# Expert layers of a routed feed-forward network: two pairs of experts per stage, inputs loaded two pairs at a time

### What does this kernel compute?

```python
x = x + xattn(layernorm(x), ctx, ctx, w_q, w_k, w_v, w_o, b_o)   # 16 heads, alibi bias
xf = layernorm(x)
logits = xf @ gate_w + gate_b
top_l, top_i = top_k(logits, 3); gates = softmax(top_l)
pos = place of each (token, k) in its expert's list; valid = pos < 64
buf = zeros(64, 64, 128).at[expert, pos].set(xf[token])
h = gelu(einsum('ecd,edh->ech', buf, w1) + b1)                    # 128 -> 512
y = einsum('ech,ehd->ecd', h, w2) + b2                            # 512 -> 128
out = x + sum over k of gate_k * y[expert_k, pos_k]
```

### What was edited?

Each step of the pipeline now takes two pairs through each stage, one after the other, so that there are 16 + 3 steps instead of 32 + 3. The inputs of two pairs come with one DMA, the input and output rings hold 16 pairs (8 loads of two), and the input ring lies in `values` instead of `vstage`. A double slot is loaded anew once both stores of the pairs that used it have landed. The tiles between the stages keep two buffers each.

```diff
+TWOS = PAIRS // 2
...
-        x_in = [stg.take(D + 1) for _ in range(XRING)]
-        y_out = [stg.take(D) for _ in range(XRING)]
+
+        x_two = [val[:, i * 2 * (D + 1):(i + 1) * 2 * (D + 1)] for i in range(XRING)]
+        x_in = [x_two[i // 2][:, i % 2 * (D + 1):(i % 2 + 1) * (D + 1)] for i in range(2 * XRING)]
+        y_out = [stg.take(D) for _ in range(2 * XRING)]
...
         def pipeline(stages):
-            for n in range(PAIRS + 3):
+
+            for n in range(TWOS + 3):
                 for lag, stage in stages:
-                    if 0 <= n - lag < PAIRS:
-                        stage(n - lag)
+                    if 0 <= n - lag < TWOS:
+                        for p in (2 * (n - lag), 2 * (n - lag) + 1):
+                            stage(p)
...
-                def load_x(p):
-                    sp.dma_start(x_in[p % XRING], x_slots_d[p * P:(p + 1) * P, :]).then_inc(s_xin[p % XRING], 16)
-
-                for p in range(XRING):
-                    load_x(p)
+                def load_x(b):
+                    sp.dma_start(x_two[b % XRING].rearrange("p (n d) -> p n d", n=2),
+                                 x_slots_d[2 * b * P:2 * (b + 1) * P, :].rearrange("(n p) d -> p n d", p=P)
+                                 ).then_inc(s_xin[b % XRING], 16)
+
+                for b in range(XRING):
+                    load_x(b)
                 for n in range(PAIRS):
                     if n + WRING < PAIRS:
                         sp.wait_ge(s_y, n + 1)
                         load_w(sp, n + WRING, *w_slots[n % WRING])
-                    if n and n - 1 + XRING < PAIRS:
-                        sp.wait_ge(s_yst[(n - 1) % XRING], 16 * ((n - 1) // XRING + 1))
-                        load_x(n - 1 + XRING)
+                    b = n // 2 - 1
+                    if n % 2 and b >= 0 and b + XRING < TWOS:
+                        sp.wait_ge(s_yst[b % XRING], 32 * (b // XRING + 1))
+                        load_x(b + XRING)
...
                 def copy_y(p):
                     dve.wait_ge(s_y_ps, p + 1)
-                    if p >= XRING:
-                        dve.wait_ge(s_yst[p % XRING], 16 * (p // XRING))
-                    dve.tensor_copy(y_out[p % XRING], bank(6 + p % 2, D)).then_inc(s_y, 1)
+                    if p >= 2 * XRING:
+                        dve.wait_ge(s_yst[p // 2 % XRING], 32 * (p // 2 // XRING))
+                    dve.tensor_copy(y_out[p % (2 * XRING)], bank(6 + p % 2, D)).then_inc(s_y, 1)
...
                 def x_transpose(p):
-                    pe.wait_ge(s_xin[p % XRING], 16 * (p // XRING + 1))
+                    pe.wait_ge(s_xin[p // 2 % XRING], 16 * (p // 2 // XRING + 1))
                     if p >= 2:
                         pe.wait_ge(s_xT, p - 1)
-                    pe.transpose(bank(p % 2, P), x_in[p % XRING][:, 0:D], ident[:]).then_inc(s_xT_ps, 1)
+                    pe.transpose(bank(p % 2, P), x_in[p % (2 * XRING)][:, 0:D], ident[:]).then_inc(s_xT_ps, 1)
```

More of the change, by code:

```diff
@@ L859, in _ @@
                         load_w(sp, n + WRING, *w_slots[n % WRING])
-                    if n and n - 1 + XRING < PAIRS:
-                        sp.wait_ge(s_yst[(n - 1) % XRING], 16 * ((n - 1) // XRING + 1))
-                        load_x(n - 1 + XRING)
+                    b = n // 2 - 1
+                    if n % 2 and b >= 0 and b + XRING < TWOS:
+                        sp.wait_ge(s_yst[b % XRING], 32 * (b // XRING + 1))
+                        load_x(b + XRING)
                 for i in range(XRING):
-                    sp.wait_ge(s_yst[i], 16 * (PAIRS // XRING))
+                    sp.wait_ge(s_yst[i], 32 * (TWOS // XRING))
                 for i in range(TILES // 2):
@@ L894, in _ @@
                         out=y_tokens_d,
-                        out_offset=bass.IndirectOffsetOnAxis(ap=x_in[p % XRING][:, D:D + 1].bitcast(U32), axis=0),
-                        in_=y_out[p % XRING], in_offset=None,
-                        bounds_check=SQ * TOPK - 1, oob_is_err=False).then_inc(s_yst[p % XRING], 16)
+                        out_offset=bass.IndirectOffsetOnAxis(ap=x_in[p % (2 * XRING)][:, D:D + 1].bitcast(U32), axis=0),
+                        in_=y_out[p % (2 * XRING)], in_offset=None,
+                        bounds_check=SQ * TOPK - 1, oob_is_err=False).then_inc(s_yst[p // 2 % XRING], 16)
             @block.scalar
```

### Where does the old version spend its time?

The page is one execution under the profiler, slowest core; times in us unless marked ns, Lnnn a source line. Parts: engine busy times, 40 slices in busy tenths (PEclk is TensorE's granted clock), DMA queues, the critical chain, the costliest instruction groups (busy, mean ns, idle before and its releaser), DMA issues. The chain is left out here.

```text
span 1372.2 us, 26538 instructions
## 1 busy us (share of the span) xinstructions
PE 1257.6 (92%) x11035; PEld 529.4 (39%) x11036; DVE 1097.6 (80%) x1171; ACT 976.3 (71%) x1789; POOL 100.4 (7%) x102
## 2 busy tenths in 40 slices
PE   3698999999999999999999999999999999733995
PEld 1255433333333333333333333333333334321553
DVE  7578999999999999999999999999999960251444
ACT  1112888888888888888888888888888889611432
POOL 5020000000000000000000000000000000024332
PEclk9655999999999999999999999999999999955998
DMA  5275015000010101000000000000000000331982
GB/s 164 47 280 138 32 46 158 35 26 34 22 36 20 40 19 40 20 36 24 33 27 29 28 29 28 31 25 35 22 37 23 11 2 1 109 121 47 352 307 71
DMA packets 39376, 88.60 MB, mean 65 GB/s; under 512 B 4450, under 2 KB 14358, under 8 KB 37344
## 3 DMA queue, kind: packets, MB, share of 16 engines
q1 hardware_dynamic: 35976, 79.92, 16.8%
q0 software_dynamic: 3280, 6.99, 2.0%
HBM read 70.28 MB, written 17.03 MB: 64 GB/s over the span
## 5 line engine op out<-in xcount | busy, mean ns | idle before, releaser
L553 DVE TENSOR_REDUCE chunk_max<-psum 128x2 f32<-128x988 f32 x832 | 981.7, 1186 | 84.0 <-PE psum L681 57.4
L485 ACT ACTIVATE probs<-psum 128x512 f32<-128x512 f32 x1632 | 883.4, 596 | 142.9 <-PE psum L699 117.2
L714 PE MATMUL psum<-probs,vstage 128*32 128x256 f32 x6528 | 530.3, 391 | 5.5 <-POOL vstage L452 4.9
L699 PE MATMUL psum<-queries,keys 64*128 64x512 f32 x1632 | 423.7, 498 | 2.9 <-ACT queries L497 1.8
L681 PE MATMUL psum<-keys,queries 64*128 64x494 f32 x1664 | 353.9, 412 | 17.5 <-DMA queries<-qc_d 14.3
L699 PEld LDWEIGHTS psum<-queries,keys 64*128 64x128 f32 x1632 | 165.7, 184 | 341.2 <-ACT probs L485 299.3
L714 PEld LDWEIGHTS psum<-probs,vstage 128*32 128x32 f32 x6528 | 131.8, 108 | 286.9 <-ACT probs L485 265.3
L681 PEld LDWEIGHTS psum<-keys,queries 64*128 64x128 f32 x1664 | 170.5, 193 | 44.8 <-issue 19.6
L452 POOL COPY vstage<-values 128x816 f32<-128x816 f32 x16 | 14.9, 935 | 948.9 <-PE psum L714 923.9
L923 ACT ACTIVATE vstage<-psum 128x512 f32<-128x512 f32 x32 | 19.1, 597 | 77.8 <-PE psum L1116 77.8
L1029 DVE TENSOR_TENSOR vstage<-psum,b_t 128x512 f32<-128x512 f32 x32 | 22.1, 692 | 44.5 <-PE psum L1126 44.5
(11 more groups left out here) (125 smaller groups left out, 399.6 us busy)
## 6 DMA issues: line engine op xcount, KB each, us to landing
w_late<-in_w SPq DMA_DIRECT2D x34, 512.0 KB, 6.9
w_pre<-in_w SPq DMA_DIRECT2D x30, 512.0 KB, 7.4
keys<-k_d SPq DMA_DIRECT2D x60, 128.0 KB
keys<-k_d SPq DMA_DIRECT2D x60, 120.0 KB
keys<-k_d SPq DMA_DIRECT2D x60, 96.0 KB
k_d<-probs SPq DMA_DIRECT2D x2, 2048.0 KB, 11.6
keys<-k_d SPq DMA_DIRECT2D x60, 64.0 KB
k_d<-vstage SPq DMA_DIRECT2D x2, 1216.0 KB, 13.3
```

The costliest lines, as they stand in the source:

```text
L485: act.activation(p_slot(u, kt, h), bank(4 + ring_score(u, kt, h) % SBANKS), ACT.Exp).then_inc(s_exp, 1)
L553: dve.tensor_reduce(chunk_max[:, o:o + 2], src[:, :, 0:AW], AX.X, ALU.max).then_inc(s_a_free, 1)
L699: pe.matmul(bank(ring_bank(ring_score(u, kt, h))), keys[u % 2][r, kt * P:(kt + 1) * P], queries[u % 3][r, :], start=True, stop=True).then_ ...
L714: m = pe.matmul(bank(7)[g * 32:(g + 1) * 32, q], staged[:, u % 2, kt, h, :], p_slot(u, kt, h)[:, q], start=(n == 0), stop=(half == 1 and k ...
```

### How fast was the old version?

| what | value |
|---|---|
| time, median of 3 runs | 1373.45 us (1370.61 to 1374.06) |
| the profiled execution: time, span | 1373.99 us, 1372.2 us |
| first TensorE work of the expert pipeline | 1256.42 us |
| last second layer of the pipeline starts | 1354.85 us |
| granted TensorE clock, 1196 to 1254 / 1254 to 1266 / 1266 to 1353 us | 0.50 / 0.62 / 1.00 |
| TensorE busy, 1266 to 1284, 1284 to 1301, 1301 to 1315, 1315 to 1333 us | 18.00 of 18, 17.00 of 17, 12.75 of 14, 18.00 of 18 |
| DMA share in the same four stretches | 0.94, 1.01, 1.04, 0.92 |

### What was predicted before the run?

The prediction took TensorE to set the time, at 2.97 us per one-pair step. From 1373.45 us it took 1.3 for the late input and 4 for alternations, added 0.3 for the first load: about 1368 us, range 1362 to 1373.5.

### Faster or slower?

New time over old: 0.9936, so faster.

The changed kernel took 1363.92 us (median of 6 runs, 1362.14 to 1367.02) against 1373.41 us for the kernel before in the same rounds: a ratio of 0.9936, 95% interval 0.9917 to 0.9955. The profiled execution took 1363.42 us with a span of 1361.6 us, 10.6 us less than before.

The account below looks back on a forecast made before the run.

Parts of the forecast that it names:

- TensorE sets the time, and grouping removes no wait on another engine: Expert pipeline: a one-pair step is 2.97 us of TensorE stages without waits; copies, bias and GELU fit well inside it.
- The saving lies in the alternation between the two forms: TensorE's stream: grouping removes 64 switches between 128*64 and 128*128 stages; 7.0 us if the whole 0.11 us belongs there.
- 0.06 us for each alternation, about 4 us in all: TensorE's stages: 0.06 us taken for each of the 64 switches between 128*64 and 128*128 removed, about 4 us.
- The ceiling of 0.11 us: First layer: the part of its time that doesn't scale with the clock, 2 x 1.01 - 1.91 = 0.11 us, assuming half clock.
- One input transpose waited for its load before; the deeper input ring takes that away, 1.3 us: TensorE's loads idled 1.49 us once for a late input, against some 0.15 usual; 16 pairs on hand save 1.3 us.
- The larger first input load costs 0.3 us: Pipeline's start: the first input load, now larger, may cost 0.3 us.
- Weights stay in time, though the steps are faster: Weight loads: asked for 12 pairs ahead; a slightly too slow DMA loses only a few microseconds over 20 loads.
- The way to a slower kernel that was named, a stall on the DMA engines: Faster steps overtax DMA, weights or stores come late: some 6 us net lost, 1379 us; slower given 0.05.
- The last stores stay as they are: Pipeline's end: the last stores and the final sums stay, with no gain or loss counted.

### Why was the prediction right in its direction and short in its size?

The main cause of the gain is that TensorE pays about 0.16 us each time its work goes from instructions on 128*64 of the array (the two layers) to instructions on 128*128 (the two transposes) or back, and that grouping two pairs takes away about half of these alternations: the traces have 123 of them before and 59 after, 64 fewer. Two pairs now take 5.30 us where twice one pair took 5.94: four alternations fewer, 0.16 us each; 64 of them are 10.2 us. With one pair per step and the same loads, but the two transposes put next to each other and the two layers next to each other, there are as few alternations per pair, and the kernel took 1365.25 us at a ratio of 0.9936 to the kernel before, the gain of the change itself. With two pairs per step and every alternation of a step kept, the kernel took 1372.25 us (one execution), and two pairs took 5.95 us.

Point by point:

- **TensorE sets the time, and grouping removes no wait on another engine.** Right. TensorE was busy in all of the steady part after, and before in all but the 1.3 us of one late input, and two pairs per step without fewer alternations left every stage as long as it had been.
- **The saving lies in the alternation between the two forms.** Right. The prediction had left open whether the fixed cost belongs to the alternation or to each stage call. With both transposes made as plain matmuls in 64-column halves, so that only one form is left, the layers fell from 1.01 and 1.02 us to 0.86 and 0.87, though a pair still went through four stages; with two pairs grouped in that form the step was 5.81 us against 2 x 2.89, so nothing was left to save. With plain matmuls over the full width, where the forms alternate and no transpose is left, the layers took 1.01 and 1.02 us again. The Trainium skill, "TensorEngine Tiling (Array Packing)", Key Properties, says that a change of the tiling mode, unlike a change of tile, drains TensorE. These runs agree in where the cost falls: 0.15 us less on either layer once its neighbours have its form. That TensorE runs empty there, they don't show by itself.
- **0.06 us for each alternation, about 4 us in all.** This is the step that failed, a term mis-sized: the runs show 0.15 to 0.175 us (0.16 from the change, (2.97 - 2.62) / 2 = 0.175 from the order by form, 0.15 on either layer with one form) and 10.2 us. It failed twice. The ceiling of 0.11 us came from comparing a first layer ahead of the clock's rise with one behind it, as 2 x 1.01 - 1.91: that finds only the part of the cost that doesn't scale with the clock. A part of it scales. At a granted clock of 0.50 the first layers of the first two pairs took 3.61 us together in the changed kernel (1258.13 to 1261.74, below), where twice the 1.91 us of one pair is 3.82, so that an alternation cost 0.21 us there against 0.16 at a clock of 1.00.

```profile
1258.13 3.68 PE L1124 MATMUL psum<-w_pre,vstage 128*64 128x512 f32 x8
1261.74 1.07 PE L1115 MATMUL psum<-ident,values 128*128 128x128 f32 x2
```

Then that ceiling was halved because it couldn't be told from a cost per call. The trace of the kernel before could have told it. Near the pipeline's end, when no input transpose is left, one first layer follows a second layer directly, at a clock of 1.00:

```profile
1349.08 1.09 PE L1137 MATMUL psum<-w_pre,vstage 128*64 128x128 f32 x16
1350.00 1.03 PE L1116 MATMUL psum<-w_late,vstage 128*64 128x512 f32 x4
1350.96 0.75 PE L1126 MATMUL psum<-ident,vstage 128*128 128x128 f32 x4
```

The two layers take 1.88 us there (1349.08 to 1350.96) instead of 1.02 + 1.01: 0.15 us less, as no alternation lies ahead of the first layer, though both stages are still called. With 10.2 us in the place of 4 the prediction's sum would have been about 1362 us. Its range of 1362 to 1373.5 us held the measured time because it was wide.
- **One input transpose waited for its load before; the deeper input ring takes that away, 1.3 us.** Right. With the order alone put back and the new loads kept, that wait was gone, the step was 2.97 us, and the ratio was 0.998 (0.9965 to 0.9995), some 2 us.
- **The larger first input load costs 0.3 us.** Right: from its issue to TensorE's first weight load of the pipeline it took 2.29 us (1254.30 to 1256.59), against 1.96 before.
- **Weights stay in time, though the steps are faster.** Right. In the steady part the DMA share rose to 1.04 to 1.06 from 0.92 to 1.04, and the median landing of a weight load from about 7 to over 10 us, but TensorE waited for no weight. The way to a slower kernel that was named, a stall on the DMA engines, didn't come about.
- **The last stores stay as they are.** Not quite: 1.1 us were given back there. Results now follow one another at some 0.9 us, GpSimd's stores at 1.27, so the last ones queue.

The pieces sum up: 10.2 and 1.3 us off the pipeline (from TensorE's first matmul in it to its last, 99.5 us before and 88.0 after), 0.3 and 1.1 us given back, and some 0.4 us less in the final gather and sums (1359.25 to the end at 1372.2 before, 1349.03 to 1361.6 after), make about 10.5 of the span's 10.6 us. The medians of the timed runs differ by 9.5 us.

### What carries over to other kernels?

Where TensorE sets the time and its stages use different shares of the array, count the alternations of form per unit of work, not only the columns: here one cost about a sixth of a 1.01 us layer. Order independent stages by form, within a step or over two units; both gave the same here, a ratio of 0.9936, with two buffers for each tile between the stages. To price a fixed cost within an engine's stream, look for a stretch in which the cost is absent at the same clock, also where a pipeline drains; two levels of the clock separate only what doesn't scale.

### What did the runs show of the hardware that was not expected?

- From one stage's start to the next one's, the cost of an alternation falls whole on the stage behind it: a first layer behind a transpose took 1.01 us also where the second layer followed it, and 0.86 us where all of the work had one form. Within one form weight loads ran ahead of their matmuls, by 0.43 us for the second of two grouped first layers, while at a change of form they started with them (both at 1331.80 us in the changed kernel). The Trainium skill, "TensorE: Matmul & The Clock Gate", Step-by-step: what each phase is for, says that weight loads are pulled ahead of matmuls in flight where the row groups don't conflict or the load goes to the background weight buffer. The trace agrees within a form, with the 0.43 us; at the change of form at 1331.80 us no load was ahead.
- A float32 transpose written as a plain matmul against the identity over all 128 columns is far dearer than the transpose: the four of a pair's hidden rows took 2.06 us instead of 0.68. In halves of 64 columns they took 0.94 us.
